# Head attention in 32-row and 32-column tiles, and a ternary feed-forward with token maxima on turned data

**Trace summary.** How to read it: one execution, slowest core, us unless ns; L and a number is a source line. 1 busy time by engine, 2 the same in 40 slices (tenths; PEclk the granted TensorE clock), 3 DMA queues, 4 the chain that set the end, 5 groups by cost and what they waited for, 6 DMA issues and landing times. The chain is left out here.

```text
span 4889.4 us, 84034 instructions
## 1 busy us (share of the span) xinstructions
PE 3887.0 (79%) x30522; PEld 2890.9 (59%) x30522; DVE 2997.9 (61%) x5789; ACT 2465.6 (50%) x5087; POOL 1710.1 (35%) x1328
## 2 busy tenths in 40 slices
PE   7554679758224849989999889988998899889987
PEld 3221269734002427767777667766776677667766
DVE  3545347665896747655775566646764666457655
ACT  1253337533232336655665556655665566556654
POOL 0000020110000027750775067705772377327740
PEclk7686689879556979989999999989998999899999
DMA  2000016400000021110110111111111111111111
GB/s 77 20 0 8 14 61 227 167 26 18 0 4 13 0 71 34 32 35 29 32 39 19 45 30 37 26 40 26 41 26 35 29 39 30 30 34 39 30 33 61
DMA packets 74688, 190.02 MB, mean 39 GB/s; under 512 B 12618, under 2 KB 32677, under 8 KB 69285
## 3 DMA queue, kind: packets, MB, share of 16 engines
q1 hardware_dynamic: 71205, 176.17, 12.6%
q0 software_dynamic: 3072, 8.39, 0.5%
HBM read 114.55 MB, written 20.45 MB: 28 GB/s over the span
## 5 line engine op out<-in xcount | busy, mean ns | idle before, releaser
L2139 PE MATMUL la_proj_ps<-layer_wa,la_xs 128*128 128x512 f32 x3456 | 953.2, 412 | 99.0 <-DVE la_xs L2351 94.7
L2139 PEld LDWEIGHTS la_proj_ps<-layer_wa,la_xs 128*128 128x128 f32 x3456 | 614.9, 191 | 215.2 <-DVE la_xs L2351 99.9
L2332 POOL TENSOR_TENSOR la_rot<-la_rot,la_rb 128x512 f32<-128x512 f32 x384 | 495.5, 1290 | 556.4 <-DVE la_rb L2371 556.4
L2335 POOL TENSOR_TENSOR la_rn<-la_norm,la_minus_half 128x8 f32<-128x8 f32 x384 | 645.0, 1680 | 0.0
L2295 ACT ACTIVATE la_pr<-la_s_ps,la_nb 128x128 f32<-128x128 f32 x1536 | 438.0, 368 | 302.4 <-DVE la_nb L2384 302.4
L2384 DVE TENSOR_REDUCE la_nb<-la_s_ps 128x4 f32<-128x512 f32 x384 | 265.7, 692 | 484.9 <-PE la_s_ps L2184 483.0
L2514 PE MATMUL lf_gu<-lf_xh,layer_wf 128*128 128x512 f32 x1152 | 408.1, 416 | 44.2 <-DVE lf_xl L2630 44.2
L2340 POOL TENSOR_TENSOR la_rot<-la_rot,la_rn 128x512 f32<-128x512 f32 x384 | 400.5, 1043 | 30.1
L2252 ACT ACTIVATE la_sq<-la_proj_ps 128x512 f32<-128x512 f32 x384 | 229.7, 598 | 221.7 <-PE la_proj_ps L2139 212.3
L2233 PE MATMUL la_t_ps<-la_oT,layer_wa 128*128 128x256 f32 x2304 | 307.9, 292 | 8.5 <-DVE la_oT L2404 8.5
L2233 PEld LDWEIGHTS la_t_ps<-la_oT,layer_wa 128*128 128x128 f32 x2304 | 291.3, 197 | 10.6 <-DVE la_oT L2404 10.6
(11 more groups left out here) (461 smaller groups left out, 8584.3 us busy)
## 6 DMA issues: line engine op xcount, KB each, us to landing
la_vm<-la_vt SPq DMA_DIRECT2D x186, 260.0 KB, 2.9
moe_raw<-in_moe_w SPq DMA_DIRECT2D x24, 1536.0 KB, 6.6
lf_raw<-in_l_wqkv SPq DMA_DIRECT2D x72, 256.0 KB, 2.7
la_raw<-in_l_w SPq DMA_DIRECT2D x54, 256.0 KB, 2.7
layer_tabs<-in_rotary SPq DMA_DIRECT2D x7, 1024.0 KB, 4.8
lf_raw<-in_l_wo SPq DMA_DIRECT2D x24, 256.0 KB, 2.8
sorted_x<-zeros SPq DMA_DIRECT2D x1, 5888.0 KB, 20.0
mb_xb<-sorted_x SPq DMA_DIRECT2D x23, 256.0 KB, 6.9
```

The source lines that it names most:

```text
L2139: last = nc.tensor.matmul(proj_ps[:, n % 2], xs[p][:, t % 2, c, :], W.wq(q, c, first, 512), start=(c == 0 and k == 0), stop=(c == C - 1 an ...
L2332: nc.gpsimd.tensor_tensor(part, part, rb[:, j % 2], ALU.add).then_inc(sum_ok, 1)
L2335: nc.gpsimd.tensor_tensor(dst, norm2[:, t % 2, j, :], minus_half[:, :], ALU.pow).then_inc(pow_ok, 1)
```

**Starting point.**

| what | value |
|---|---|
| median of 3 runs | 4890.84 us (4887.23 to 4899.14) |
| the profiled execution's own time | 4891.33 us |
| its span | 4889.4 us |
| busy in the span | TensorE 3887.0 us (79%), VectorE 2997.9 (61%), ScalarE 2465.6 (50%), GpSimd 1710.1 (35%) |
| first head attention, 1025 to 1190 us | TensorE 138.74, VectorE 117.58, ScalarE 60.74, GpSimd 0.00; granted clock 0.96 |
| ternary stage with its layer norm, 1190 to 1465 us | TensorE 85.29, VectorE 220.31, ScalarE 87.61, GpSimd 22.18; granted clock 0.60 |
| second head attention, 1490 to 1740 us | TensorE 168.56, VectorE 176.52, ScalarE 70.21, GpSimd 1.58; granted clock 0.85 |
| mix of heads, records of 900 to 1600 us | 139 records, 64.4 us busy |

**Computes.**

```python
q = (query @ Wq + bq).reshape(B, Tq, 16, 16)
kv = (context @ Wkv + bkv).reshape(B, Tk, 2, 16, 16)
attn = softmax(einsum('bqhd,bkhd->bhqk', q, kv[:, :, 0]) * 16 ** -0.5)
out = einsum('bhqk,bkhd->bqhd', attn, kv[:, :, 1]).reshape(B, Tq, 256) @ Wo + bo
```

```python
def act_quant(x):                     # the scale of a token: its largest magnitude
    scale = 127.0 / clip(max(abs(x), axis=-1), 1e-05)
    return clip(round(x * scale), -128, 127) / scale
h = act_quant(x) @ ternary(w1).T
h = silu(depthwise_conv1d(h, conv_w, 3 taps) + conv_b)
y = act_quant(h) @ ternary(w2).T
```

```python
hg = (layernorm(shift(x)) * g + bln) @ W1 + b1     # 256 -> 2 x 682
a, gate = split(hg, 2)
x = (a * gelu(gate)) @ W2 + b2 + x
```

**Modification.** Head attention: the scores of a tile are matmuls over 32 rows (two heads) for each of four row strips, each strip into its own bank; the mix writes 32 rows (two heads) per matmul, in four column strips that follow each other. The maximum and the difference are one operation each over all four banks. The product with the inverse sum goes from VectorE to GpSimd, except in the tiles with relative terms.

```diff
-                    for k, off, h0, n in pieces:
-                        c = h0 // HC
-                        last = nc.tensor.matmul(
-                            s_ps[:, k, off * E:(off + n) * E], q_sb[:, g % 2, c, t * P:(t + 1) * P],
-                            kblk[:, g // GB, c, h0 - c * HC:h0 - c * HC + n, :].rearrange("p h e -> p (h e)"),
-                            start=True, stop=True)
+                    for c in range(C):
+                        for r in range(QUADS):
+                            rows = slice(2 * HD * r, 2 * HD * (r + 1))
+                            last = nc.tensor.matmul(
+                                s_ps[:, r, c * 2 * E:(c + 1) * 2 * E], q_sb[rows, g % 2, c, t * P:(t + 1) * P],
+                                kblk[rows, g // GB, c].rearrange("p j e -> p (j e)"), start=True, stop=True)
...
-                    for j in (first_j, first_j + 1):
-                        last = nc.tensor.matmul(o_ps[:, c], vblk[0:MK, g // GB, c * HC + j, :],
-                                                pT[0:MK, g % 2, c * HC + j, :],
-                                                start=(j == 0), stop=(j == HC - 1))
+                    for j in range(2):
+                        for r in range(QUADS):
+                            x = place(r, c, j)
+                            last = nc.tensor.matmul(o_ps[2 * HD * r:2 * HD * (r + 1), :], vblk[0:MK, g // GB, x, :],
+                                                    pT[0:MK, g % 2, x, :], start=(j == 0), stop=(j == 1))
...
-                    for k, h0, n in banks:
-                        last = nc.vector.tensor_reduce(st[:, h0:h0 + n], sview(k, n), AX.X, ALU.max)
-                    own(last)
-                    for k, h0, n in banks:
-                        last = tt(e[:, h0:h0 + n, :], sview(k, n), bc(st[:, h0:h0 + n], 2, [P, n, E]),
-                                  ALU.subtract)
-                    last.then_inc(s_free, 1)
+                    quad = st.rearrange("p (r y) -> p r y", r=QUADS)
+                    own(nc.vector.tensor_reduce(quad, sview, AX.X, ALU.max))
+                    tt(by_quad(e), sview, bc(quad, 3, [P, QUADS, 2 * C, E]), ALU.subtract).then_inc(s_free, 1)
...
+            @block.gpsimd
+            def _(pool):
+                def divide(i, _):
...
+                    pool.wait_ge(inverted, i + 1)
+                    if i >= 2:
+                        pool.wait_ge(turned, NB * (i - 1))
+                    nc.gpsimd.tensor_tensor(prob[:, i % 2, :, 0:E], ex[:, i % 2],
+                                            bc(stat[:, i % 2, 2, :], 2, [P, NH, E]), ALU.mult
+                                            ).then_inc(prob_ready, 1)
```

```diff
-                            own(nc.vector.scalar_tensor_tensor(out=v, in0=hidden(i, g, 0),
-                                                               scalar=conv[:, i, 0:1], in1=v, op0=ALU.mult,
-                                                               op1=ALU.add))
...
-                        nc.vector.tensor_reduce(peak[:, g % 2], act_sb[:, g % 2].rearrange("p i t -> p t i"),
-                                                AX.X, ALU.max, apply_absolute_value=True).then_inc(peaked, 1)
+                        for j in range(TG):
+                            n = TG * g + j
+                            dve.wait_ge(turned, n + 1)
+                            nc.vector.tensor_reduce(col[:, g % 2, 2, j:j + 1],
+                                                    pt_ps[:, n % 2].rearrange("p i t -> p (i t)"), AX.X, ALU.max,
+                                                    apply_absolute_value=True).then_inc(peaked, 1)
+                        dve.wait_ge(peaked, TG * (g + 1))
+                        token_scales(own, g).then_inc(scales, 1)
...
+                    def left(g):
+                        for i in range(FBC):
+                            v = act_sb[:, g % 2, i]
+                            pool.wait_ge(centre_ready, FBC * g + i + 1)
+                            n = FBC * g + i
+                            nc.gpsimd.tensor_tensor(left_sb[:, n % 2], hidden(i, g, 0),
+                                                    conv[:, i, 0:1].to_broadcast([P, G]), ALU.mult
+                                                    ).then_inc(left_own, 1)
+                            pool.wait_ge(left_own, n + 1)
+                            nc.gpsimd.tensor_tensor(v, v, left_sb[:, n % 2], ALU.add).then_inc(left_ready, 1)
...
                     for g in range(NG):
-                        if g >= 2:
-                            pe.wait_ge(y_taken, C * (g - 1))
+                        pe.wait_ge(silu, FBC * (g + 1))
+                        for j in range(TG):
...
+                                last = nc.tensor.transpose(pt_ps[:, n % 2, i, :],
+                                                           act_sb[:, g % 2, i, j * P:(j + 1) * P], K.ident[:, :])
...
+                        spread_over_partitions(sp_ps, g).then_inc(spread, 1)
```

```diff
-                    for u in range(2):
+                    for u in range(1 if i == FIC - 1 else 2):
...
+                    if i == FIC - 1:
+                        nc.scalar.activation(hg[0:P // 2, k % 2], gu_ps[P // 2:P, k % 2, 0], ACT.Gelu,
+                                             bias=B1[P // 2:P, FIC + i:FIC + i + 1]).then_inc(gelu_ready, 1)
```

More of the change, by code:

```diff
@@ L946 @@
 MA = E + R
-BANK_HEADS = G // E
+QUADS = HC // 2
 def head_attention(nc, K, X, XN, norm, ctxT, W, gate, tag, relative):
@@ L1093, in cols, with wait_prob @@
             return X[:, c, start:start + G]
+        rel_tiles = lambda i: sum(first(x) for x in range(i + 1))
         with semaphores(nc, tag, "moved", "blocks", "qy", "t_dve", "t_act", "scores", "s_free", "less",
-                        "exped", "prob", "turned", "copied", "mixed", "ctx", "added", "own") as (
-                moved, blocks, qy_ready, dve_took, act_took, scores, s_free, less, exped, prob_ready,
-                turned, copied, mixed, ctx_ready, added, dve_own), \
+                        "exped", "inverse", "prob", "prob_rel", "turned", "copied", "mixed", "ctx", "added", "own") as (
+                moved, blocks, qy_ready, dve_took, act_took, scores, s_free, less, exped, inverted, prob_ready,
+                prob_rel, turned, copied, mixed, ctx_ready, added, dve_own), \
                 nc.Block(no_gpsimd_drain=True) as block:
+            def wait_prob(eng, i):
+                if first(i):
+                    eng.wait_ge(prob_rel, rel_tiles(i))
+                else:
+                    eng.wait_ge(prob_ready, i + 1 - rel_tiles(i))
             if relative:
@@ L1203, in value_block @@
                     for c in range(C):
-                        last = tt(vblk[0:MK, b, c * HC:(c + 1) * HC, :],
-                                  bc(vx[0:MK, b, c * P:(c + 1) * P], 1, [MK, HC, P]),
-                                  head_cols[0:MK, :, :], ALU.mult)
+                        for j in range(2):
+                            dst = vblk[0:MK, b].rearrange("p (r y) d -> p r y d", r=QUADS)
+                            src = vx[0:MK, b, c * P:(c + 1) * P].rearrange("p (r j d) -> p r j d", j=2, d=HD)
+                            last = nc.vector.tensor_copy(dst[:, :, 2 * c + j, j * HD:(j + 1) * HD], src[:, :, j, :])
                     last.then_inc(blocks, 1)
@@ L1249, in normalise @@
                     dve.wait_ge(exped, i + 1)
+                    if relative and not first(i) and (i == 1 or first(i - 2)):
+                        dve.wait_ge(turned, NB * (i - 1))
+                        nc.vector.memset(prob[:, i % 2, :, E:MA], 0.0)
                     own(nc.vector.tensor_reduce(total, ex[:, i % 2], AX.X, ALU.add))
-                    own(nc.vector.reciprocal(inverse, total))
+                    nc.vector.reciprocal(inverse, total).then_inc(inverted, 1)
+                    if not first(i):
+                        return
+                    dve.wait_ge(inverted, i + 1)
                     if i >= 2:
                         dve.wait_ge(turned, NB * (i - 1))
-                    if relative and not first(i) and (i == 1 or first(i - 2)):
-                        nc.vector.memset(prob[:, i % 2, :, E:MA], 0.0)
                     out = prob[:, i % 2, :, 0:E]
[L1257 to L1267, removed]
+                    own(tt(out, ex[:, i % 2], bc(inverse, 2, [P, NH, E]), ALU.mult))
+                    for r in range(R):
+                        own(tt(tmp[:, :, :], bc(rel_mask[:, r, :], 1, [P, NH, E]), out, ALU.mult))
+                        last = nc.vector.tensor_reduce(prob[:, i % 2, :, E + r:E + r + 1], tmp[:, :, :],
+                                                       AX.X, ALU.add)
+                        own(last)
+                    nc.vector.nop().then_inc(prob_rel, 1)
                 def add(g, m):
@@ L1600 @@
 FBC = FB // P
+SHARED = 2
 SPAD = S + 2
@@ L1653, in bit_ffn, with spread_over_partitions @@
         minus_magic = sb("minus_magic", [P, 1])
```

(109 more changed lines are left out.)

159 lines of the change are left out of this document (81 added, 78 removed).

**Outcome.** Change in run time: -1.5%.

| what | before | after |
|---|---|---|
| median | 4891.28 us (4886.57 to 4899.14, 6 runs) | 4811.49 us (4800.40 to 4836.90, 6 runs) |
| profiled execution, its span | 4891.33, 4889.4 us | 4836.90, 4835.1 us |
| busy TensorE, VectorE, ScalarE, GpSimd | 3887.0, 2997.9, 2465.6, 1710.1 us | 3818.4, 2905.8, 2472.6, 1853.4 us |

The ratio is 0.9845, with an interval of 0.9825 to 0.9865: 79.8 us less.

The account below looks back on a forecast made before the run. The prediction took VectorE to bound the head attentions and TensorE the layers. Attentions 65, ternary feed-forward 10 and layers 30 made 105 us off 4890.84, so 4785 us, likely within 4730 to 4835.

Parts of the forecast that it names:

- In the two head attentions VectorE sets the pace: Head attentions: VectorE's operations limit the 32 token tiles; relieving it saves about 1.7 us per tile.
- 65 us from the attentions: Both head attentions: 65 us less in all, with some loss to GpSimd's latency counted.
- 51 us to VectorE's operations: Head attentions: product moved to GpSimd and pieces joined, about 1.7 us less per tile, 51 us over 30 tiles.
- some 10 at the end of each stage to the last mix: End of each attention stage: the last group's mix shrinks by some 10 us if four column tiles overlap.
- First ternary pass, 10 us: Ternary feed-forward, first pass: reciprocals and most peak reductions leave VectorE, gaining 10 us.
- Second ternary pass, 0 us: Ternary feed-forward, second pass: GpSimd's left tap, over 17 us per group, makes a new loop that eats the gain: 0 us.
- Six matmuls fewer in 24 groups of the layers, 30 us: Layers: TensorE runs back to back at 0.47 us for two matmuls; 34 us less, of which 30 survive waits.
- The other-side way: GpSimd twice as slow beside VectorE: second ternary pass grows 4 x 17 us, attentions gain nothing, near 4930 us; slower 0.03.

**Why the prediction was right in its total and wrong in some of its steps.**

The forecast was 4785 us, 4730 to 4835; measured were 4811.5 us. The gain was 80 us instead of 105. That the total came near is in part luck: the cause named for the largest term was not the one, and one term put at nothing was a loss.

**Main cause of the outcome.** The attentions' matmuls in 32-row and 32-column tiles took away work that TensorE had been doing back to back. In the profiles the two attentions fell from 480.9 to 418.2 us, 51.6 of these 62.7 us with the product still on VectorE, and to 402.2 us in a kernel with the same attention code that ran at a higher granted clock. The layers gave another 14 us, and the ternary feed-forward cost 16 us: with the old ternary code put back and all else changed the kernel took 4795.9 us, against 4811.5.

**"In the two head attentions VectorE sets the pace": this step failed.** With the product moved from VectorE to GpSimd in the kernel of before, and nothing else, the time stayed (4894.8 us against 4893.8, ratio 0.9992 to 1.0017), while VectorE's busy time in 100 us of the stage fell from 79.8 to 64.5 us. TensorE was busy for 91 of them. With the small matmuls and the joined operations, and the product left on VectorE, the attentions took 429.3 us, 51.6 less than before; this run keeps the maximum and the difference joined, so the matmuls and the joining are not told apart there. An estimate from VectorE's rows bounds the joining: the two operations went from 3.1 to 2.9 us a tile, which is 9 us over 32 tiles. Only with the small matmuls in place did the product on GpSimd pay, 11 to 27 us over both stages. The forecast read VectorE's list of operations and priced what left it, but not TensorE's list: TensorE's 91.86 us of 100 could be read in the profile before.

**65 us from the attentions: about right, by other terms.** The stages gave 63 to 79 us. The forecast gave 51 us to VectorE's operations and some 10 at the end of each stage to the last mix. The runs put most of the gain on TensorE's side (51.6 us with the product left on VectorE) and 11 to 27 us on the product. That the sum came near 65 is luck. The mix of half a group went from 7.5 us (four runs of 1.88) to 1.92 at full clock, a factor of 3.9, in every group and not at the stage's end alone, and a tile's scores from 2.24 to 0.81 us. A part of that came back as waiting: TensorE waited 23.0 us for GpSimd's products in the first attention, where it had waited 11.6 for VectorE's, and its granted clock fell there from 0.92 to 0.79.

**First ternary pass, 10 us: the size was off.** It gave 5.5 us. No run changed this pass alone, so that the reciprocals taken from VectorE (26.8 us before in both passes, 1.4 after) are the cause is likely but not shown.

**Second ternary pass, 0 us: this step failed too, by 22 us.** The loss of the tap to GpSimd was priced by GpSimd's own durations, as a new loop that would just eat the gain. That price was nearly right, 17 us a group against 19.9 measured. What the runs showed is two other costs. First, VectorE and GpSimd held each other up: beside GpSimd's taps VectorE's product took 1.75 us instead of 0.68 and its rounding 1.30 instead of 0.43, and with the tap back on VectorE the pass was 14.2 us shorter in spite of 40 more operations; that also ended 19.2 us in which VectorE waited for GpSimd, and the two are not told apart. Second, TensorE's product y has one buffer where it had two, and VectorE emptied it only after the next convolution and rounding; with the addition put ahead of them alone the pass was 7.9 us shorter. Both edits together made it 20.6 us shorter and the kernel 4787.4 us.

**Six matmuls fewer in 24 groups of the layers, 30 us: the size was off.** The pace of 0.47 us for two held, but TensorE's busy time in the six feed-forwards fell by 28.3 us and not by 34, and they shortened by 18.1 us. 10.5 us went into one wait: TensorE for the second part of the hidden values from VectorE, 4.6 us in 6 times before and 15.1 in 18 after. Why the busy time fell by 28 us and not 34 was not traced. The forecast let 4 us go to waits; here, where the values come just ahead of the matmuls that use them, work taken from TensorE became waiting.

**The other-side way** (GpSimd twice as slow beside VectorE, no gain in the attentions) did not come about: GpSimd's product took 2.27 us in the attentions, and of its two tap operations the product took 1.08 and the sum 1.41, against 1.09 for a sum of that size before. The larger slowing fell on VectorE, whose operations came to take up to three times as long.

**What to carry to other kernels.**

Before pricing what leaves one engine, read every engine's busy time in the same short window, and the granted clock: here a TensorE at 91% and a clock of 0.97 was the pace, and 15 us less of VectorE's work beside it gave nothing. Before handing one of two halves of elementwise work to GpSimd, see what VectorE does at that time: here a product of two inputs in SBUF became up to 2.6 times as long and a rounding within SBUF three times, which ate up what 40 operations fewer had saved. Where an output has one buffer, put the operation that empties it ahead of the work for later groups.

**What the runs showed of the hardware.**

VectorE's slowing beside GpSimd depends on the operation. With GpSimd at work on data in SBUF, a product of two SBUF operands (512 columns) went from 0.68 to 1.75 us and a rounding within SBUF from 0.43 to 1.30; the attention's difference, one operand of it in PSUM, took 1.44 us beside products on GpSimd, and 1.44 in the kernel with that product on VectorE. The Trainium skill, page "SBUF — State Buffer", section "Who interferes with whom", says that VectorE and GpSimd share a pair of ports under an exclusive lock, that an operation of VectorE with two SBUF inputs contends with GpSimd's reads, that tensor_scalar can when it runs in a two-port mode, and that one SBUF input outside those modes doesn't. This trace agrees for the product, the rounding (in which mode it ran no run shows) and the difference. The last rule has no more than the difference here: the attention's sum (1.43 us), which has one SBUF operand too, fell beside work of GpSimd only once in 32 times.

Column tiles of 32 ran the fp32 mix 3.9 times as fast (7.5 to 1.92 us) and row tiles of 32 the scores 2.8 times (2.24 to 0.81). The Trainium skill, page "TensorEngine Tiling (Array Packing)", section "Theoretical Speedup", gives up to 4 for dimensions of at most 32; the trace stays within it.

TensorE had less work in the attentions after, and its granted clock there fell, from 0.92 to 0.79 in the first and from 0.83 to 0.71 in the second, and the same code then took different times: 418.2 us for both stages in this profile, 402.2 in the run with the tap on VectorE (0.83 and 0.76). Right after a wait of 7.23 us for GpSimd's product four records of a projection took 3.31 us (at 1054.84), and 1.98 at 1059.25: TensorE had come back from the wait at, for the most part, the lower of its two levels, 1.2 GHz of 2.4. The same mix of half a group, near the end of the first stage, in TensorE's timeline of the whole change:

```profile
1166.77 3.54 PE L1178 MATMUL a_o<-a_pT,a_vblk 77*32 77x512 f32 x16 [0.72 <-ACT a_ctx L1308]
```

and with the ternary tap on VectorE, the attention's code being the same:

```profile
1152.31 1.92 PE L1178 MATMUL a_o<-a_pT,a_vblk 77*32 77x512 f32 x16 [0.72 <-ACT a_ctx L1308]
```

That the clock's ups and downs make the wider scatter after (4800 to 4837 us) is likely but was not tested.

Left open: why VectorE stood 2.3 to 2.7 us between the first two memsets of five layers in the kernel with the product back on VectorE, 13 us in all, and in none of the other kernels, whose layers take 0.04 us there; and why GpSimd's first elementwise operation after its reductions over the partitions came late. It was late by 8.6 us at the end of the ternary stage of before (loads of the next stage issued from 1464.03, GpSimd at 1472.66), by 6.3 us at the start of the second pass after, and with the tap back on VectorE by 8.9 us at the end again. In the trace a MODIFY_POOL_CONFIG of GpSimd stands ahead of it each time (at 1464.15 before, at 1280.93 after); that this is the cause was not tested. Each second pass that is compared here holds one such late start, of 6.3 to 8.9 us, so the differences of the passes hold at most 2.6 us of it.
